# Attention and implicit-convolution layer: a hand-placed order of work replaced by a list scheduler over six shared PSUM banks

**Profile.** One profiled execution on the slowest core, in us unless ns is written; L12 is line 12 of the kernel. 1 busy time (PEld: TensorE's weight loads), 2 busy tenths in 40 slices (PEclk: granted clock), 3 DMA queues, 4 the chain that ended last, 5 costly groups with the idle time before them and its releaser, 6 DMA issues.

```text
span 622.3 us, 8806 instructions; the slowest of 8 cores (612.1 to 622.3 us)
## 1 busy us (share of the span) xinstructions
PE 572.7 (92%) x3046; PEld 358.1 (58%) x3046; DVE 383.3 (62%) x634; ACT 330.2 (53%) x638; POOL 384.0 (62%) x302
## 2 busy tenths in 40 slices
PE   0769999999999999999999999899899999988997
PEld 0568646554355544556655455344335777667997
DVE  3948977575564676554466567656564746775443
ACT  1511254466655466554654555546477677515662
POOL 4600094667975759349977769957889655415550
PEclk9978888888888999999999999989898999899999
DMA  8044281031740345206273032450303003030001
GB/s 236 29 102 101 74 193 39 1 14 55 176 33 2 20 101 108 13 2 120 51 111 60 2 19 48 106 68 2 18 1 20 2 36 18 35 102 35 2 35 68
DMA packets 20580, 35.11 MB, mean 56 GB/s; under 512 B 7672, under 2 KB 9272, under 8 KB 20536
## 3 DMA queue, kind: packets, MB, share of 16 engines
q1 hardware_dynamic: 18792, 32.19, 29.0%
q10 hardware_dynamic: 1744, 2.36, 1.2%
HBM read 9.36 MB, written 3.15 MB: 20 GB/s over the span
## 4 chain that ended last, share of the span: by engine, by line
PE 72%; DVE 9%; issue 6%; ACT 5%; SPq 3%; POOL 3%; DMA 2%; ACTq 0%; POOLq 0%; DVEq 0%
PE score_t L862 14%; PE acc_o L877 14%; PE side L839 10%; PE side L942 8%; PE side L827 6%; PE acc_d L891 5%; PE side L811 4%; DVE halfmax L1339 3%; PE side L978 3%; SPq L769 2%; ACT probs L1087 2%; PE side L919 2%; POOL probsum L651 2%; DMA y_first<-in_x 2%; PE acc_d L942 1%
## 5 line engine op out<-in xcount | busy, mean ns | idle before, releaser
L1339 DVE TENSOR_REDUCE halfmax<-side 128x1 f32<-128x512 f32 x384 | 246.3, 683 | 146.6 <-PE side L839 145.8
L1087 ACT ACTIVATE probs<-score_t 128x512 f32<-128x512 f32 x384 | 220.2, 601 | 171.5 <-PE score_t L862 166.0
L862 PE MATMUL score_t<-qp,kp 97*128 97x512 f32 x384 | 175.8, 460 | 8.0 <-ACT probs L1087 7.5
L651 POOL TENSOR_TENSOR probsum<-probs 128x1024 f32<-128x1024 f32 x42 | 99.1, 2376 | 113.3 <-ACT probs L1087 74.6
L839 PE MATMUL side<-kp,qp 96*128 96x512 f32 x384 | 158.3, 424 | 2.3 <-DVE halfmax L1339 1.8
L862 PEld LDWEIGHTS score_t<-qp,kp 97*128 97x128 f32 x384 | 75.5, 198 | 114.7 <-ACT probs L1087 62.3
L651 POOL TENSOR_TENSOR probsum<-probsum,probs 128x1024 f32<-128x1024 f32 x48 | 113.1, 2382 | 1.5 <-ACT probs L1087 1.3
L877 PE MATMUL acc_o<-probs,v 128*32 128x512 f32 x768 | 101.3, 649 | 0.0
L839 PEld LDWEIGHTS side<-kp,qp 96*128 96x128 f32 x384 | 77.6, 202 | 22.1 <-DVE halfmax L1339 11.0
L877 PEld LDWEIGHTS acc_o<-probs,v 128*32 128x32 f32 x768 | 21.0, 114 | 47.9 <-issue 31.1
L942 PE MATMUL side<-tent_hi,stage 128*128 128x264 f32 (+3 forms) x156 | 46.4, 298 | 2.0 <-DVE y_first L1400 1.3
(11 more groups left out here) (169 smaller groups left out, 762.3 us busy)
## 6 DMA issues: line engine op xcount, KB each, us to landing
qp<-stage SPq DMA_DIRECT2D x72, 128.0 KB, 2.4
kp<-zw SPq DMA_DIRECT2D x72, 128.0 KB, 2.4
y_first<-in_x SPq DMA_DIRECT2D x6, 512.0 KB, 6.1
rden<-kp SPq DMA_DIRECT2D x44, 64.0 KB, 6.8
attn<-in_x SPq DMA_DIRECT2D x4, 512.0 KB, 4.3
out_y<-y_first SPq DMA_DIRECT2D x3, 512.0 KB, 2.7
v<-in_x SPq DMA_DIRECT2D x3, 512.0 KB, 6.3
out_y<-v SPq DMA_DIRECT2D x3, 512.0 KB, 2.6
```

The source lines that it names most:

```text
L651: e.tensor_tensor(total, before, probs[:, u % PROB_RING, heads, :], ALU.add).then_inc(done, 1)
L862: pe.matmul(score_t[k % 2][:], kp[0:3 * D + 1, s, j, t * P:(t + 1) * P], qp[0:3 * D + 1, s, qc, j, :], start=True, stop=True).then_inc(st_ ...
L1087: act.activation(probs[:, u % PROB_RING, j, :], score_t[k % 2][:], ACT.Exp, scale=SCALE).then_inc(exp_done, 1)
L1339: dve.tensor_reduce(halfmax[:, half, col, keys:keys + 1], side[BANK["smax", a, k]][:], AX.X, ALU.max).then_inc(smax_read, 1)
```

**Timings so far.**

- time (median of 3): 614.38 us
- profiled execution, slowest core, span: 622.3 us (the cores 612.1 to 622.3)
- PE busy: 572.7 us, 92% of the span, 3046 instructions
- PE weight load, DVE, ACT, POOL busy: 358.1, 383.3, 330.2, 384.0 us
- granted TensorE clock, mean of core 5: 0.931
- chain that ended last: PE 72%, DVE 9%, issue 6%, ACT 5%, DMA queue of SP 3%, POOL 3%, DMA 2%

**Task.**

```python
x = x + attention(_gn(x))            # qkv, softmax(q k^T / sqrt(32)) v, projection, bias
x = x + depthwise_conv(_gn(x))       # 11 x 11 kernels, padding 5
# the 11 x 11 kernel of a channel is a weighted sum of 4 "tents" (points):
d = relu(1 - (|dy| + |dx|) / radius)           # per point, over the 11 x 11 grid
kernels = matmul(weights, d)                   # (384, 4) x (4, 121)
```

**Change tried.** The kernel is written anew around a list scheduler. What it does:

- schedule() with its hand-set positions goes. plan() lists every piece of work of every engine with a duration, a due time and what it waits for, and Work.order() runs them in a small model of the engines; the order in which they started in the model is the order of the instructions.
- The two banks of the scores and the sets of banks of the rest become one pool of six banks, given out in that model; acc_o and acc_d keep a bank each.
- PROB_RING goes from 3 to 4. Sums go over four and four key tiles in every half (before: 4, 2, 2 in seven of the twelve halves, 4, 4 in four, 8 in the last), so the groups of products with ones go from 30 to 24. VectorE takes one of the two additions at three (first batch) or two (second batch) of every eight steps, and both in the last half; before, GpSimd made them all up to step 84 and VectorE the rest.
- Convolution: blocks of 4 x 8 pixels, one f32 product for each block instead of three fp32r products for each block of 2 x 16. ScalarE alone writes the normalised pixels four times (repeat); the weights are multiplied in by VectorE as it empties the turn (z). No high and low parts. The six windows of rows per channel tile have 34 columns a row.
- The constants come in one load, the first group of heads is packed in two halves over two queues, the reciprocal goes by way of DRAM, stores are halves of a channel tile.

```diff
-PROB_RING = 3
-PV_LAG = 2
-DEN_GROUPS = [(4, 2, 2)] * 5 + [(4, 4)] * 3 + [(4, 2, 2)] * 2 + [(4, 4), (8,)]
-PAIR, HALVES_X = 2, 2
-HALF_X = IMG // HALVES_X
+PROB_RING = 4
+DEN_GROUPS = [(4, 4)] * HALVES
+BLOCK_Y, BLOCK_X = 4, 8
+BLOCKS = IMG // BLOCK_X
+Z_RING, REPEAT_RING = 4, 6
+WINDOWS = ((0, 1), (2,), (3,), (4,), (5,), (6, 7))
...
+DVE_ADDS_FROM = LAST - KT
+DVE_HELPS = ((2, 5, 7), (5, 7))
+def by_pool(u):
+    if u in DEN_FIRST:
+        return 0
+    if u >= DVE_ADDS_FROM:
+        return 0
+    return ADDS - (u % KT in DVE_HELPS[u * BATCHES // LAST])
...
+COLUMN_US = .00047
+PE_OUT, OUT, LAND = .23, .09, 2.2
+TILE_US = QN * COLUMN_US
+POOL_BANKS = 6
+MOST = {"scores": 3, "smax": 3, "turn": 2, "win": 2, "v": 2, "qk": 2, "proj": 3, "gn": 1, "max_rows": 1}
...
+    def order(self, arrivals):
...
+            for e, lanes in self.lanes.items():
+                if clock[e] > now:
+                    continue
+                best = None
+                for kind, lane in lanes.items():
+                    if at[e][kind] == len(lane):
+                        continue
+                    name, us, due, after, opens, frees, lag = lane[at[e][kind]]
+                    if best and best[2] <= due or any(ready.get(n, WAITING) > now for n in after):
+                        continue
+                    if opens and (open_tiles.get(opens[0], 0) >= MOST[opens[0]] or min(free.values()) > now):
+                        continue
+                    best = lane[at[e][kind]]
...
             def scores(u, j):
...
-                if k >= 2:
-                    pe.wait_ge(exp_done, k - 1)
-                pe.matmul(score_t[k % 2][:], kp[0:3 * D + 1, s, j, t * P:(t + 1) * P],
+                ps = bank_of(pe, ("scores", u, j))
+                pe.matmul(ps[:], kp[0:3 * D + 1, s, j, t * P:(t + 1) * P],
                           qp[0:3 * D + 1, s, qc, j, :], start=True, stop=True).then_inc(st_full, 1)
...
-                        for part, (zp, tp) in enumerate(((z_hi, tent_hi), (z_lo, tent_hi), (z_hi, tent_lo))):
-                            mm = pe.matmul(out_rows[:, lo - top:end - top, left:right], zp[:, c % Z_RING, at, :],
-                                           tp[:, ys_in, xs_in], start=(first and h == 0 and part == 0),
-                                           stop=(last and h == HALVES_X - 1 and part == 2), skip_group_check=True)
+                mm = pe.matmul(rows[:, lo - top:end - top, left:right], z[:, (b * CHUNKS + c) % Z_RING, k],
+                               tent[:, lo - up:end - up, left - side:right - side], start=first,
+                               stop=(k == BLOCKS - 1 and r == WINDOWS[w][-1]), skip_group_check=True)
...
+                act.activation(repeats[:, n % REPEAT_RING].rearrange("c p y x k -> c p y k x"), pixels, ACT.Identity,
+                               bias=shift[1][:, 0:1], scale=rstd[1][:, 0:1]).then_inc(repeated, 1)
...
+                dve.tensor_tensor(z[:, n % Z_RING], banks[BANK["turn", b, c]][:].rearrange("q (k c) -> q k c", c=P),
+                                  weights, ALU.mult).then_inc(z_ready, 1)
```

More of the change, by code:

```diff
@@ L112, in sum_free, with by_dve @@
     return same[-1] + 1 if same else 0
-GN_LINKS = [6, 6]
+DVE_ADDS_FROM = LAST - KT
[6 more added lines that the diff above has]
+    return ADDS - (u % KT in DVE_HELPS[u * BATCHES // LAST])
+def by_dve(u):
+    return 0 if u in DEN_FIRST else ADDS - by_pool(u)
+POOL_ADDS = [sum(by_pool(t) for t in range(u)) for u in range(LAST + 1)]
+DVE_ADDS = [sum(by_dve(t) for t in range(u)) for u in range(LAST + 1)]
+GN_LINKS = [6, 4]
 MEAN_READ = 2
@@ L426 @@
-DVE_ADDS = [sum(dve_adds(t) for t in range(u)) for u in range(LAST + 1)]
-ATTN_PARTS = [job[1:] for job in ORDER if job[0] == "attn_hi"]
-def unit(k):
-    half, rest = divmod(k, MAX_UNITS)
-    j, rest = divmod(rest, MAX_UNITS // HG)
-    tile, keys = divmod(rest, QC)
-    return j, half * MT + tile, keys
-PLACES = (("q", 0, 0), ("k", 0, 0), ("q", 1, 1), ("k", 1, 0), ("q", 2, 0), ("k", 2, 1))
 def xn_order(b):
@@ L455, in xn_count, with unit, conv_us @@
     return XN_PARTS * b + xn_order(b).index((ct, h)) + 1
-def build(nc, x, out, wqkv, wproj, bproj, gavg, ident, convw, coord, radius, lin_x, band, lin_y, band_y):
+def unit(k):
+    half, rest = divmod(k, MAX_UNITS)
+    keys, rest = divmod(rest, MAX_UNITS // QC)
+    j, tile = divmod(rest, MT)
+    return j, half * MT + tile, keys
+def conv_us(r, k):
+    (lo, end), (left, right) = reach_y(r), reach_x(k)
+    return .03 + (end - lo) * (right - left) * 4 * COLUMN_US
+COLUMN_US = .00047
+PE_OUT, OUT, LAND = .23, .09, 2.2
@@ new lines, with __init__, put @@
+TILE_US = QN * COLUMN_US
+POOL_BANKS = 6
+MOST = {"scores": 3, "smax": 3, "turn": 2, "win": 2, "v": 2, "qk": 2, "proj": 3, "gn": 1, "max_rows": 1}
+WAITING, MAX_LEAD = 1e6, 2.
+class Work:
+    def __init__(self):
+        self.lanes, self.time = {}, {}
+    def put(self, engine, name, us, due, after=(), opens=None, frees=None, lag=None):
+        self.lanes.setdefault(engine, {}).setdefault(name[0], []).append((name, us, due, after, opens, frees, lag))
+    def order(self, arrivals):
+        bank, before, holder = {}, {}, {}
+        free, given, open_tiles = dict.fromkeys(range(POOL_BANKS), 0.), [], {}
+        ready, clock, started = dict(arrivals), dict.fromkeys(self.lanes, 0.), []
+        at = {e: dict.fromkeys(lanes, 0) for e, lanes in self.lanes.items()}
+        events = {0.} | set(arrivals.values())
+        while events:
+            now = min(events)
+            events.discard(now)
+            for when, kind in [g for g in given if g[0] <= now]:
+                open_tiles[kind] -= 1
+            given = [g for g in given if g[0] > now]
+            for e, lanes in self.lanes.items():
[11 more added lines that the diff above has]
+                    best = lane[at[e][kind]]
+                if best is None:
+                    continue
+                name, us, due, after, opens, frees, lag = best
+                at[e][name[0]] += 1
+                started.append((now, len(started), name))
+                clock[e] = now + us
+                ready[name] = now + us + (lag or (PE_OUT if e == "PE" else OUT))
+                events |= {clock[e], ready[name]}
+                if opens:
+                    n = min(free, key=lambda i: free[i])
+                    bank[opens], before[opens], holder[n] = n, holder.get(n), opens
+                    free[n] = WAITING
+                    open_tiles[opens[0]] = open_tiles.get(opens[0], 0) + 1
+                if frees:
+                    free[bank[frees]] = ready[name]
+                    given.append((ready[name], frees[0]))
+        left = [lane[at[e][kind]][0] for e, lanes in self.lanes.items() for kind, lane in lanes.items()
+                if at[e][kind] < len(lane)]
+        if left:
+            raise ValueError(f"no order for {left}")
+        self.time = {name: t for t, _, name in started}
+        return [name for _, _, name in sorted(started)], bank, before, holder
@@ new lines @@
+CONV_FROM, CONV_PACE = 66, 1.7
+STORE_AT = (3, WINDOWS_CT - 1)
+ARRIVALS = {("x_in", 0): 4.8, ("x_in", 1): 7., ("x_in", 2): 9.2, ("gavg_in",): 5., ("consts_in",): 7.,
+            ("w_in", 0): 10.2, ("w_in", 1): 11.2, ("w_in", 2): 13., ("w_in", 3): 17.5, ("wproj_in",): 20.}
+WORK = plan()
+ORDER, BANK, BEFORE, LAST_IN = WORK.order(ARRIVALS)
+ATTN_PARTS = [job[1:] for job in ORDER if job[0] == "attn_hi"]
+PLACES = (("q", 0, 0), ("k", 0, 0), ("q", 1, 1), ("k", 1, 0), ("q", 2, 0), ("k", 2, 1))
+PACKED = 16 * len(PLACES)
@@ L543, in build @@
         dev = [sb(f"dev{i}", [P, CT]) for i in range(2)]
-        spread = [sb(f"spread{i}", [P, CT]) for i in range(2)]
+        spread = sb("spread", [P, CT])
         gvar = [sb(f"gvar{i}", [P, 1]) for i in range(2)]
@@ L547, in build @@
         shift = [sb(f"shift{i}", [P, 1]) for i in range(2)]
-        wscale = sb("wscale", [P, CT, POINTS])
-        wshift = sb("wshift", [P, CT, POINTS])
-        score_t = [psum(f"score_t{i}", [P, QN]) for i in range(2)]
-        side = [psum(f"side{i}", [P, QN]) for i in range(4)]
+        with ExitStack() as early:
+            xn_hi, xn_lo = [early.enter_context(nc.sbuf_tensor(f"xn_{part}", [P, CT, TOK], F32R)) for part in ("hi", "lo")]
+        y_second = sb("y_second", [P, CT, TOK])
+        repeats = sb("repeats", [P, REPEAT_RING, POINTS, BLOCK_Y, BLOCK_X, BLOCKS])
+        ys = [y_first[:], y_second[:]]
+        banks = [psum(f"bank{i}", [P, QN]) for i in range(POOL_BANKS)]
         acc_o = psum("acc_o", [P, QN])
         acc_d = psum("acc_d", [P, QN])
-        side += [acc_d, acc_o] + score_t
-        loaded = sem("loaded")
         gavg_loaded = sem("gavg_loaded")
+        consts_loaded = sem("consts_loaded")
+        convw_loaded = sem("convw_loaded")
         w_loaded = [sem(f"w_loaded{i}") for i in range(len(W_PARTS))]
@@ L577, in build @@
         xn_hi_ready = sem("xn_hi_ready")
+        xn_lo_ready = sem("xn_lo_ready")
```

(116 more changed lines are left out.)

976 lines of the change are left out of this document (459 added, 517 removed).

**Effect.** New time over old: 0.9597, so faster.

The kernel takes 590.8 us (median of 4 runs, 587.35 to 591.76) against 614.45 us before: the ratio is 0.9597, with a 95% interval of 0.9567 to 0.9627, so 24 us less.

A forecast was written before the change was run, and what follows sets the result against it. The prediction took TensorE to bound the attention stage. Its terms, 614 - 6 (products with ones) - 4 (convolution) - 23 (waits) + 7 (lower clock), gave about 588 us, range 562 to 622.

The forecast's parts named there:

- Products with ones, 6 us: Attention steps on TensorE: six of the 30 groups of products with ones go, at 0.99 us each, 6 us saved.
- Convolution, 4 us and the end hardly moves: Convolution on TensorE: only smaller blocks at the edges gain, perhaps 4 us in all; the kernel's end hardly moves.
- Waits in the steps, 20 to 25 us: TensorE's waits in the attention steps: half of some 45 us to go, 20 to 25 us, nearly all on the path.
- The reason for fewer waits (three open score tiles in a pool of six banks, a fourth buffer): Attention steps: these, with an order made from durations, were to remove half of some 45 us of waits.
- A lower clock takes back 7 us: TensorE's clock: a denser stream may be granted less, taking back 5 to 8 us, counted as 7 us.
- The 0.81 at 80 to 120 us: Old kernel's window at 80 to 120 us: TensorE, busy 39.62 of 40 us, was granted a clock of 0.81 only.

**Why the prediction was right, and where its steps were not.**

The forecast was 588 us, made of 6 us for products with ones, 4 us for convolution and 23 us for waits in the steps, less 7 us for a lower clock. Measured are 590.8 us. The sum is near, but only one of its four terms is right: that it came within 3 us is in good part luck.

**What took the time away.** Two words are used here. Work is the sum, over TensorE's products, of the usual distance from a product's start to the next start at full clock; pause is what a stretch of the kernel has beyond its work, waiting and products at a lower clock together. TensorE's work fell by 12 us (492.3 to 480.4 us). Another 8 us of pauses went ahead of the first product for a maximum, and 8 more between it and the last product with the values, a stretch called the middle: 28 us on a typical core of the profiled executions. The time fell by 24 us; most of the difference is that the profiled execution of the new kernel was its shortest (587.35 us against a median of 590.8).

So less work is the largest single cause, 12 us, and the earlier start the second: in the old kernel, moving nothing but the making of the convolution's tents behind the emptying of the first q and k tiles gained 7.8 us. For the 8 us in the middle no single part is shown. With all the named resources of the change put back together (own banks for the scores, three probability buffers, the old sums, no early additions on VectorE, the first group packed whole) the new kernel took 593.1 us, so these are not needed. With nothing changed but the durations that its scheduler believes in, it took 669.9 us, so an order can cost ten times those 8 us, a part of it by a lower clock. The order is the likeliest cause, and that is argued, not shown: the new convolution, the single load of the constants, the reciprocal by way of DRAM and the halved stores stayed in every run of the new kernel. They changed the load of other engines too (GpSimd's busy time is 311.5 us and was 384.0) and were not tried apart.

**Products with ones, 6 us: right.** 24 groups in place of 30, 5.9 us of work less; with the old sums alone put back in the new kernel the middle grew by 6.0 us, and the time by about 5 us.

**Convolution, 4 us and the end hardly moves: too small, and wrong on the end.** Work fell by 7.6 us (72.9 to 65.3). A full chunk was forecast at 1.5 to 1.6 us and took 1.53 against 1.62, but chunks near an edge gain more, since the smaller blocks leave out more of the padding: 1.00 us against 1.31 to 1.33 us. Before, instructions of 154 and 198 columns started 0.109 us apart, like the 0.108 us of a turn's 128 columns, so cutting them had not paid. The end got 7.0 us shorter all the same, and mainly for a reason that was not in the forecast: half of the last projection, 6.1 us of products, runs inside the steps now. That moves work and does not remove it.

**Waits in the steps, 20 to 25 us: the term that was mis-sized.** The forecast took the waits at some 45 us and half of them as removable. By the starts the middle of the old kernel had 76 to 80 us of pauses, and only 8 us of them went (75.8 to 67.4 us, the old kernel with its tents moved against the new one). From the first score product on the pauses ahead of score products and of q and k products fell by 13 and 6 us on core 1, but those ahead of the maxima and the products with the values rose by 4 each. TensorE's waits on core 1, before and then after (sum, times, longest):

```profile
PE score_t L862 <- ACT probs L1087: 8.3, 20, 2.0
PE side L839 <- DVE halfmax L1339: 3.3, 5, 2.1
```

```profile
PE bank L845 <- DVE halfmax L1272: 6.6, 13, 2.3
PE bank L845 <- ACT probs L1056: 3.5, 2, 3.1
...
PE bank L864 <- ACT probs L1056: 1.3, 4, 0.5
```

Waiting moved from exponentials to VectorE's maxima, perhaps because VectorE took over additions from GpSimd: its busy time rose from 383.3 to 430.1 us. With these additions back on GpSimd, and the other parts back with them, VectorE was busy for 376.1 us, and the pauses ahead of the maxima were 13 us in place of 22 from the first score product on, but 10 in place of 4 ahead of it. By themselves the additions were not tried.

**The reason for fewer waits (three open score tiles in a pool of six banks, a fourth buffer): not shown to be it.** Put back alone, at most two open score tiles cost 6.5 us, banks of their own (which allow two open tiles as well) 14 us, and three buffers 3.6 us, hardly clear of the noise; all of them, with three further parts, cost 2.3 us in all. A part taken out makes the scheduler find another order, and the order can be worth more than the part: with own banks alone the first score product came 9 us later, after work that was not urgent. The pauses between the first product for a maximum and the first score product were 16 us with own banks alone and 14 with everything back, against 6 in the new kernel; from there to the last product with the values they were 69, 50 and 61 us. So the new kernel's order is not the best even for its own steps. One piece of the order was tried by itself: the old kernel with single in place of paired products with the values gained 3.4 us.

**The start was left out.** The forecast put nothing on it. The first product for a maximum comes at 33.9 us and not at 44.3. In the old kernel VectorE made the convolution's tents, needed some 430 us later, ahead of emptying the first q and k tiles: 12 us, 8.6 of them in three instructions of 28 and 12 columns that ran beside GpSimd's splitting of weights. With only the tents moved the old kernel gained 7.8 us, a third of the whole result. The profile of the old kernel holds these rows. Packing the first group of heads in halves gains another 4 us at the first maximum; with it packed whole again the time rose by about 2 us, too little to be sure of.

**A lower clock takes back 7 us: it did not.** The 0.81 at 80 to 120 us belongs to that one execution: six of its eight cores had 0.81 in all of 80 to 200 us, and core 0, with TensorE busy for 38.05 of 40 us where core 5 had 39.62, was granted 0.91. The new kernel's core 4 was granted 1.00 in the same window, busy for 37.56 us. What lowered the six cores is open; a full TensorE alone is not shown to. In the old kernel's other executions counted here, and in those of the new kernel, cores are granted 0.97 to 0.99 in the mean, that is the upper of the two levels (2.4 and 1.2 GHz) nearly all the time. The term for waits, nearly three times what was measured, was offset by this one, by the start and by convolution.

What stays open: what takes out the 8 us of pauses in the middle beyond the pairing; which of the parts put back took 11 us of pauses out of the steps, and so hid what own banks cost (VectorE's additions alone were not tried); and how the fixed lists could serve the maxima as well as the scores.

**What to carry to other kernels.**

Read where the first instruction of the bounding engine waits, and what the engine before it does then: work that is needed much later, at the head of an in-order list, was worth as much here as all the pauses that went in the steps. When the order comes out of a scheduler, take a part out alone and also all parts together, since each variant gets an order of its own whose luck can exceed the part's worth; and feed the scheduler measured durations, as wrong ones cost 79 us here. Before a clock is taken from one window, compare the cores of that execution.

**What the runs showed of the hardware that was not expected.**

VectorE's addition of two 128 x 1024 f32 tiles in SBUF takes 1.30 us while GpSimd adds nothing, and 1.6 to 2.4 us in the means of the new kernel's four groups, where GpSimd adds too. Groups of core 1, before and then after:

```profile
L651 DVE TENSOR_TENSOR probsum<-probsum,probs 128x1024 f32<-128x1024 f32 x16 | 20.2, 1300 | 1.5 <-ACT probs L1087 1.5
```

```profile
L666 DVE TENSOR_TENSOR probsum<-probsum,probs 128x1024 f32<-128x1024 f32 x20 | 37.2, 1866 | 3.8 <-ACT probs L1056 2.0 <-POOL probsum L666 1.8
L666 DVE TENSOR_TENSOR probsum<-probs 128x1024 f32<-128x1024 f32 x10 | 15.9, 1590 | 4.0 <-ACT probs L1056 2.2 <-PE acc_d L888 1.8
L666 DVE TENSOR_TENSOR y_first<-probs 128x1024 f32<-128x1024 f32 x5 | 12.1, 2413 | 0.0
L666 DVE TENSOR_TENSOR y_first<-y_first,probs 128x1024 f32<-128x1024 f32 x5 | 10.3, 2053 | 0.4 <-ACT probs L1056 0.4
```

The scheduler counts 1.25 us for it, so in the mean an addition given to VectorE is later than its order assumes. The other surprise: in the old kernel a VectorE instruction of 28 columns with two inputs in SBUF took 4.27 us beside GpSimd's splitting of weights, ending 0.04 us after it, and 0.19 us once it had been moved behind.
